# Moving the next batch's normalisation to later blocks of attention, and a split of its first 512 tokens to the end of the batch before

## The edit

In attention, the next batch's statistics move from blocks 0 to 7 to blocks 20 to 27, the variance from block 8 to 28, the root from 9 and 10 to 28 and 29, the scaling from 11 to 14 to 30 to 33, the turns from blocks 12, 14, 16, 18 to 32, 34, 36, 38. The turns share a PSUM bank with the output projection's first half, so where there is a projection they now wait for it, instead of the projection for them. In the mixing layer, the split of the next batch's first 512 tokens is done at the end of the batch before, the fillers at a batch's start are gone unless it is the first batch (which had none), and those at its end go from 10 to 3.

```diff
-NEXT_ROOT, NEXT_APPLY, NEXT_TURNS = 10, 11, (12, 14, 16, 18)
+NEXT_STATS, NEXT_ROOT, NEXT_APPLY, NEXT_TURNS = 20, 29, 30, (32, 34, 36, 38)
...
             def turn_back(t):
                 pe.wait_ge(given, groups * (t // TC + 1))
-                if t == 0 and ahead is not None:
-                    pe.wait_ge(ahead.kept, NT // 2)
...
                 if ahead is not None and block in NEXT_TURNS:
+                    if wout is not None:
+                        pe.wait_ge(added, TC)
                     ahead.tensor_turn(pe, NEXT_TURNS.index(block), 3)
...
-                    if block < NT:
-                        ahead.vector_stats(dve, block)
-                    if block == NT:
+                    if 0 <= block - NEXT_STATS < NT:
+                        ahead.vector_stats(dve, block - NEXT_STATS)
+                    if block == NEXT_STATS + NT:
                         ahead.vector_spread(dve)
...
             def ffn_up(n):
-                if i == 0:
-                    pe.wait_ge(x_low, KD * (c + 1))
+                if i == 0 and (c > 0 or not begun):
+                    pe.wait_ge(x_low, KD * (c + (not begun)))
...
-            if begun:
-                keep_busy(pe, m, m.ps[:, 4, :], 12)
             ffn_up(0)
...
             if begin:
                 pe.wait_ge(coming.stored, NT // 2)
-                keep_busy(pe, m, m.ps[:, 4, :], 10)
+                keep_busy(pe, m, m.ps[:, 4, :], 3)
...
         def _(act):
-            split_x(0)
             if not begun:
+                split_x(0)
                 second.scalar(act)
...
             if begin:
                 coming.scalar_root(act)
+                act.wait_ge(ahead.kept, NC)
+                split_x(0)
             roots(1)
...
         def _(dve):
                 if t == 2:
-                    dve.wait_ge(x_low, KD * NC)
+                    dve.wait_ge(x_low, KD * (NC - begun))
...
         def _(pool):
-            def split_x(c):
+            def split_x(c, done):
                 for k in range(KD):
-                    pool.wait_ge(x_high, KD * c + k + 1)
+                    pool.wait_ge(x_high, KD * done + k + 1)
...
-                if i == 0:
-                    split_x(c)
+                if i == 0 and (c > 0 or not begun):
+                    split_x(c, c - begun)
...
+            if begin:
+                split_x(0, NC - begun)
```

## The program it belongs to

```python
def _layernorm(x, axis=-1, eps=1e-05):
    m = jnp.mean(x, axis=axis, keepdims=True)
    v = jnp.var(x, axis=axis, keepdims=True)
    return (x - m) / jnp.sqrt(v + eps)
...
xn = _layernorm(x)
x = x + L0_attn(xn) + L0_ffn(xn)    # causal attention, 16 heads of 16; 2 shared + 16 routed experts
xn = _layernorm(x)
x = x + L1_attn(xn) + L1_ffn(xn)    # differential attention, 8 heads of 2 maps; gated feed-forward
xn = _layernorm(x)
x = x + L2_attn(xn) + L2_ffn(xn)    # time mixing (shifted mixes, a scan), channel mixing; ternary feed-forward
xn = _layernorm(x)
x = x + L3_attn(xn) + L3_ffn(xn)    # causal attention with projection; LoRA experts
...
def _L2_ffn_ref(x, w_gate_up, w_proj):
    gu = jnp.einsum('bsd,hd->bsh', x, wq_gu)
    gate, up = jnp.split(gu, 2, axis=-1)
    h = jax.nn.silu(gate) * up
    hn = rms_norm(h)
    return jnp.einsum('bsh,dh->bsd', hn, wq_p)
```

## The kernel as it stood

| | before |
|---|---|
| median of 3 runs, us | 4112.5 (4108.13 to 4115.94) |
| profiled execution: time, span, us | 4117.94, 4116.2 |
| mean granted TensorE clock (share of full) | 0.957 |
| TensorE busy | 3582.3 us, 87% |
| VectorE busy | 2657.3 us, 65% |
| ScalarE busy | 1792.9 us, 44% |
| GpSimd busy | 813.8 us, 20% |

### One profiled run, no edit

How to read it: one execution, slowest core, us unless ns; L and a number is a source line. 1 busy time by engine, 2 the same in 40 slices (tenths; PEclk the granted TensorE clock), 3 DMA queues, 4 the chain that set the end, 5 groups by cost and what they waited for, 6 DMA issues and landing times. The chain is left out here.

```text
span 4116.2 us, 62860 instructions
## 1 busy us (share of the span) xinstructions
PE 3582.3 (87%) x23634; PEld 2139.5 (52%) x23634; DVE 2657.3 (65%) x5896; ACT 1792.9 (44%) x2806; POOL 813.8 (20%) x1018
## 2 busy tenths in 40 slices
PE   6888888888788889898958999989988988989998
PEld 3434344343573654737425675766735744754662
DVE  7768767687585764758555545637656765765765
ACT  2363643635645454564544434333063046026216
POOL 3112120121230210202003323312201311310320
PEclk9999999999899999999978999999999999999999
DMA  6414224132400000000010000001000000000000
GB/s 204 137 39 134 78 83 139 42 122 90 149 18 6 27 1 32 1 6 27 6 60 26 31 6 26 31 26 59 1 6 26 2 1 32 2 1 32 1 1 11
DMA packets 147085, 177.11 MB, mean 43 GB/s; under 512 B 16384, under 2 KB 123392, under 8 KB 146688
## 3 DMA queue, kind: packets, MB, share of 16 engines
q1 hardware_dynamic: 139008, 153.81, 11.6%
q0 software_dynamic: 6144, 16.79, 1.2%
q10 hardware_dynamic: 1632, 2.49, 0.2%
HBM read 126.40 MB, written 51.38 MB: 43 GB/s over the span
## 5 line engine op out<-in xcount | busy, mean ns | idle before, releaser
L775 DVE TENSOR_REDUCE arena<-ps 128x2 f32<-128x1024 f32 (+3 forms) x768 | 697.4, 951 | 107.0 <-PE ps L743 103.0
L967 ACT ACTIVATE arena<-ps 128x1024 f32<-128x1024 f32 (+3 forms) x768 | 573.1, 814 | 178.9 <-PE ps L882 175.0
L967 ACT ACTIVATE attention<-ps 128x1024 f32<-128x1024 f32 (+3 forms) x384 | 286.5, 811 | 201.2 <-PE ps L882 201.2
L899 PE MATMUL ps<-arena 128*17 128x512 f32 (+3 forms) x3072 | 337.5, 512 | 4.9 <-DVE arena L1051 4.9
L1051 DVE TENSOR_TENSOR arena<-arena,tri 128x256 f32<-128x256 f32 x512 | 208.6, 422 | 194.1 <-ACT arena L967 189.7
L2648 ACT ACTIVATE arena<-ps 128x256 f32<-128x256 f32 x192 | 63.6, 381 | 613.6 <-PE ps L2590 577.4
L882 PE MATMUL ps<-arena 64*128 64x512 f16 (+3 forms) x1536 | 246.6, 342 | 87.6 <-ACT arena L967 64.7
L882 PEld LDWEIGHTS ps<-arena 64*128 64x128 f16 x1536 | 70.7, 93 | 423.0 <-ACT arena L967 350.6
L899 PE MATMUL ps<-attention,live 128*33 128x512 f32 (+3 forms) x1536 | 288.8, 499 | 0.0
L743 PE MATMUL ps<-arena 64*128 64x512 f16 (+3 forms) x1536 | 235.4, 333 | 17.6 <-DVE arena L775 16.7
L1224 PE MATMUL ps<-gated_parts,weight_parts 128*128 128x256 f32 x1536 | 207.7, 288 | 44.2 <-DVE operands L1325 44.2
(11 more groups left out here) (335 smaller groups left out, 7045.5 us busy)
## 6 DMA issues: line engine op xcount, KB each, us to landing
arena<-w_experts SPq DMA_DIRECT2D x128, 256.0 KB, 3.1
acc<-sums SPq DMA_DIRECT2D x16, 1024.0 KB, 5.9
x_next<-sums SPq DMA_DIRECT2D x16, 1024.0 KB, 8.4
arena<-slots_x SPq DMA_DIRECT2D x32, 512.0 KB, 4.6
slots_y<-arena SPq DMA_DIRECT2D x32, 512.0 KB, 4.2
sums<-acc SPq DMA_DIRECT2D x24, 512.0 KB, 2.9
making<-basis SPq DMA_DIRECT2D x16, 768.0 KB, 6.9
slots_x<-arena SPq DMA_DIRECT2D x1, 4096.0 KB, 28.0
```

Of the source, the lines that this page charges most:

```text
L775: dve.reduce_max(a.mp[:, 2 * j:2 * j + 2, qt, c], out[:, :, 0:w], AX.X).then_inc(self.pair_out, 1)
L899: last = pe.matmul(m.ps[width * hh:width * hh + w, unit % 2, q0:CH], a.v[:, kt, vh, :], a.p[:, (pairs * n + hh // 2) % ring, hh % 2, q0:CH ...
L967: act.activation(a.p[:, v % ring, :, q0:CH], m.ps[:, b:b + 2, q0:CH], ACT.Exp, scale=HD ** -0.5).then_inc(exped, 1)
```

## Measured

The kernel now needs 1.3% less time.

The changed kernel takes 4057.43 us (median of 4 runs, 4055.44 to 4062.46) against 4111.99 us (4108.13 to 4115.94): ratio 0.9869, 95% interval 0.9852 to 0.9886, so 54.6 us or 1.3% faster. The forecast, 4087 us with a range from 4064 to 4108, had the direction right and the size too small.

What follows compares the result with a forecast made beforehand. Attention was taken as bound by a chain TensorE, ScalarE, VectorE, and mixing-layer batch starts as held by GpSimd's split. 4112.5 less 19 (attention) and 9 (mixing layer) gave 4084, shaded to 4087 us, range 4064 to 4108.

Steps and rivals of the forecast that it cites:

- the 28 us that the forecast added up for them: Whole kernel: 19 us from twelve attention calls plus 9 us from the mixing layer.
- 19 were forecast: Attention: net gain of 1.6 us a call over 12 calls, 19 us.
- 9 were: Mixing layer: 3 us at each of three batch starts; a few tenths at batch ends might be eaten; 9 us in all.
- VectorE's relief in the first 16 blocks: Attention blocks 0 to 18: moving the normalisation out returns 2.84 us plus perhaps 0.3 of statistics, 3.1 us a call.
- The cost at the new place: Attention blocks 20 to 39: four turns, 2.6 us, half hidden, plus 0.2 us for VectorE; cost 1.5 us a call.
- 0.2 us for VectorE's part: Attention blocks 20 to 39: VectorE has room, busy 0.69 of 4 us in one stretch, so it costs 0.2 us.
- 1.6 forecast: Attention call: 3.1 us gained less 1.5 us cost, net 1.6 us a call.
- One layer's sum carried to all twelve calls: Attention: net 1.6 us a call taken for 12 calls, 19 us, though the other layers' calls were not read.
- The start of a batch: Mixing layer, three batches: first two products start at once, the third waits for a join; 3 us a batch.
- The clock outside the loops: Stages between attention loops: the sum of gains held no term for the clock there.
- a loss, from the dropped fillers: Mixing layer: dropped fillers leave TensorE at a lower clock, so the batch starts give nothing.
- its slower case: Turns and kept copies cost 4.6 us a call against 3.1 gained, batch starts give nothing: 4131 us; slower, chance 0.10.

## Afterwards

### Why the prediction was right in direction and too small

The main cause has two parts. In the profiled pair, 33.3 of 62.5 us come from shorter 48-block loops in attention, and 27.2 us from the unedited stages between the loops of layers 0 and 3: TensorE ran the same products there, the granted clock was at half for 62.7 us less, and TensorE was busy 26.8 us less. The forecast had the first part too small and put the second at nothing. With attention's edits alone the kernel took 4060.47 us against 4108.52, with the mixing layer's alone 4107.58.

What the edits themselves gave is near the 28 us that the forecast added up for them, but by luck: attention's loops gave about 27.6 us where 19 were forecast, and the mixing layer 2.3 where 9 were. (27.6 is an estimate from the calls that no further low clock lengthened: 2.2 us a call in layer 0, 3.8 in layer 1 and 0.9 in layer 3, four calls each.) What put the time below the forecast's range is the rest, the clock: by this estimate about 25 of the 54.6 us.

**VectorE's relief in the first 16 blocks: right, and a little under-sized.** The forecast counted 3.1 us a call for taking the next batch's normalisation out of the first blocks. Layer 3's first 16 blocks went from 30.50 to 26.66 us, 3.84 us, and the next eight from 16.98 to 16.37, another 0.6. VectorE's busy time in the first 16 fell from 23.77 to 16.11 us, and each group of four diagonal blocks now takes 6.53 us, where two that held the variance, the root and the scaling had taken 16.56 us together.

**The cost at the new place: the mechanism was right for the turns, both terms too small.** The forecast took half of the four turns as hidden (1.3 us) and 0.2 us for VectorE's part, 1.5 us a call in all. In layer 3 blocks 24 to 31 grew by 1.24 us and blocks 32 to 39 by 2.35, 3.6 us together. The latter had ScalarE busy 12.63 and TensorE 11.86 of 13.36 us, and 2.6 us of turns went nearly in full into the time. The 1.24 us are VectorE's, whose room the forecast had read from a single 4 us with 0.69 us of work: its busy time in these blocks rose from 5.96 to 9.41 us at an unchanged 14.02 us of TensorE, which now waits 1.1 us for a triangle behind the root's small steps. So layer 3's loop gained only 0.85 us (88.91 to 88.06), against 1.6 forecast.

**One layer's sum carried to all twelve calls: the step that failed in the loops.** Layer 1's loops gained 3.8 to 5.0 us and layer 0's 2.2 to 5.2. In layer 1's third call the first 16 blocks gave 4.1 us, the next eight, where two turns had stood on a TensorE busy 22.10 of 23.81 us, gave 1.75, blocks 24 to 31 nothing, and blocks 32 to 39 took back 2.05. In layer 0 blocks 16 to 23 gave 2.2 us even in its shorter calls, where a turn had waited 2.2 us for the copy of the turn before it (VectorE was busy 14.15 of 15.90 us). Three calls also lost more low clock: two of layer 0, which it had made 88.8 and 90.3 us instead of 87.3, and layer 1's first, 116.09 us instead of 114.6 to 114.8. In all the loops gave 33.3 us where 19 were forecast.

**The mixing layer: 9 us forecast, 2.3 in the trace.** The start of a batch did give 2.9 us (28.19 to 25.29 us from the stage's first instruction on GpSimd to VectorE's scan), as forecast. Two things took it back. The scalings at the end of a batch, beside GpSimd's new split, took 4.68 us instead of 2.67, two of them 1.45 and 1.37 instead of 0.41; the first batch, which has that end but not the shorter start, took 165.96 us instead of 164.91, so it cost about 1 us. The Trainium skill, page "SBUF — State Buffer", section "SBUF: two separate sides", says that VectorE and GpSimd share a pair of ports which one instruction holds exclusively; the trace agrees, with 1.37 against 0.41 us. And in the middle of a batch the granted clock fell to 0.50 for 3.4 us, in products that had run at 1.00 before, which cost 1.7 us (32 products took 8.86 us instead of 7.17). The same fall shows in the second and third batch of all three kernels with the mixing layer's edits and of none of the three without them, so it comes with the edits. The period of the second batch so went from 147.35 to 146.95 us only.

**The clock outside the loops: put at nothing in the forecast, and the step that failed most.** The only change of the clock in the forecast was a loss, from the dropped fillers, in its slower case. The three stretches between layer 3's loops, each from one call's last exponential to the next call's first, went from 245.6 or 245.7 us each to 242.60, 239.65 and 239.64 us with the same instructions. Behind the third loop eight products of 512 columns took 5.34 us in a stretch with a granted clock of 0.57 before and 2.83 us at 1.00 after. Over the whole trace the clock was at half for 355 us before and 277 after. The Trainium skill, page "TensorE: Matmul & The Clock Gate", section "What's actually happening", says that the clock goes by how busy the engine has been and has two settings. The records here show only full and half, 2.4 and 1.2 GHz; but behind layer 3's third loop before, the clock fell after TensorE had been busy for 7.79 of 8.10 us. The last eight blocks of the loop were the same in both traces (13.42 us in each), and five fillers (products whose result nobody uses) late in every loop moved the stretches either way: with them the kernel before lost 10 us in its loops, won more than that back in the stretches, and took 4104.97 us, while the changed kernel took 4080.19, 22.8 us more for 13 us of fillers. With the mixing layer's edits alone, layer 3's stretches also took 239.6 to 241.3 us, though that layer was not touched. So the moved work is not needed for this part. That it hangs on when a stage meets the clock's changes fits all six traces, but it is argued and not shown, as each kernel has one trace and a kernel's executions differ by themselves.

Inside layer 0's loop the moved work did bear on the clock: in all 12 calls of the three kernels with the normalisation in early blocks, the clock fell to half some 19 to 21 us behind the first exponential, and in none of the 12 calls with it in late blocks. TensorE was busy 49 to 63% of the time from 16 to 19 us in the former and 78 to 91% in the latter. In layer 3 the same happened in four of 12 calls; in three of them, which had a low clock at the loop's start like the rest, the first 16 blocks took 30.9 us against 30.4 to 30.5.

How large the change's own gain is can be said only roughly: the loops give 33.3 us in one pair of kernels and 32.1 us in the pair with fillers (1179.7 against 1147.6 us), while the totals differ by 54.6 and 24.8 us. Outside the loops the clock worked for the change in the first pair and against it in the second. Why the clock falls behind the same instructions at one time and not at another was not taken apart further.

### What to carry to other kernels

Side work woven into a loop should stand where its engine has room, and each engine that it uses has to be looked at: VectorE's part cost 1.2 us a call in its new blocks of layer 3 and nothing in layer 1, and TensorE's turns cost nearly their full time in blocks where TensorE and ScalarE were nearly full. Read one call of every kind before one call's sum is multiplied. And when the clock of TensorE changes at the same places in every batch, split a difference into edited and unedited stages before it is explained: unedited ones moved by nearly as much as the edited ones here (27.2 and 33.3 us), and a kernel with a small delay added shows how much of a gain hangs on that.

### What the runs showed of the hardware that was not expected

- Adding 13 us of TensorE work to the kernel before cost nothing that could be measured (4104.97 against 4108.52 us), and the same work cost the changed kernel 22.8 us (4080.19 against 4057.43 us).
- The granted clock fell during or just behind 32 products of 8 columns, after TensorE had been busy for 7.79 of 8.10 us: the eight products behind them took 5.34, 4.22 or 2.83 us in different kernels with the same instructions.
- Two VectorE scalings of 128x256 beside GpSimd's subtraction took 1.45 and 1.37 us instead of 0.41.
